# Routing three batches of a mixture-of-experts layer inside attention: the stages moved to other groups, the padding written first and by two DMA queues

### What is the reference?

```python
x = x + attn(layernorm(x))        # causal; scores = QK/sqrt(8) + lam * (tanh(Q) J) tanh(K), softmax, V, Wo
x = x + moe_top1(layernorm(x))    # argmax of x @ router_w.T picks one of 8 experts per token
x = x + state_space(layernorm(x))
x = x + moe_top2(layernorm(x))
# an expert: down(silu(gate(x)) * up(x)), 128 -> 352 -> 128
```

### Which lines change?

In attention, the 12 hosted tiles are handled as eight (batches 0 and 1) and four (batch 2). The eight tiles' statistics move to turn 11, their Newton steps to turn 12 and their normalising to turn 13. Batch 2's statistics and Newton steps stand in turn 14 behind the last maxima's split (`maximum_parts`, in turn 14 at unit 1) instead of ahead of it. Transposes, copies and logits are spread over turns 14 and 15, one batch at a time; the ranks move from unit 8 to unit 9 of turn 15. The Newton steps exist twice, on 8 columns and on 4.

In `region_ffn`, GpSimd writes its row constants and the padding tile ahead of the hosted tiles' remaining scatters instead of behind them, and the eight padding stores are split between the queues of SyncE and ScalarE, in both mixtures.

```diff
@@ -396,22 +396,30 @@
 
             def host(t, i):
 
-                if (t, i) == (LAST - 3, 0):
-                    dve.wait_ge(*misc_read(misc_turn("out", w.n // TT - 1)))
+                n = w.n // TT
+                if (t, i) == (LAST - 6, 7):
+                    dve.wait_ge(*misc_read(misc_turn("out", n - 2)))
                     dve.wait_ge(stacked, all_stacked)
+                    R.stats_of(dve, w, x_sb, link, 0, w.n - TT)
+                if (t, i) == (LAST - 5, 7):
+                    R.rstd_by_newton(dve, w, link, 0, w.n - TT)
+                if (t, i) == (LAST - 4, 2):
                     dve.wait_ge(lo_ready, 4 * B)
-                    R.stats_of(dve, w, x_sb, link)
-                    R.rstd_by_newton(dve, w, link)
+                    R.normalise(dve, w, x_sb, 0, w.n - TT)
+                if (t, i) == (LAST - 3, 2):
+                    dve.wait_ge(*misc_read(misc_turn("out", n - 1)))
+                    R.stats_of(dve, w, x_sb, link, w.n - TT, w.n)
+                    R.rstd_by_newton(dve, w, link, w.n - TT, w.n)
                 if (t, i) == (LAST - 3, 6):
-                    R.normalise(dve, w, x_sb)
-                if (t, i) == (LAST - 2, 0):
-                    for n in range(w.n // TT):
-                        dve.wait_ge(R.turns, n + 1)
-                        nc.vector.tensor_copy(w.xnT[:, n * S:(n + 1) * S], free_banks[:, n * S:(n + 1) * S]
+                    R.normalise(dve, w, x_sb, w.n - TT, w.n)
+                for k, at in enumerate(((LAST - 3, 4), (LAST - 3, 7), (LAST - 2, 0))):
+                    if (t, i) == at:
+                        dve.wait_ge(R.turns, k + 1)
+                        nc.vector.tensor_copy(w.xnT[:, k * S:(k + 1) * S], free_banks[:, k * S:(k + 1) * S]
                                               ).then_inc(R.xnT_ready, 1)
                 if (t, i) == (LAST - 2, 3):
                     dve.wait_ge(later_in, 32)
-                    dve.wait_ge(R.logits, w.n // TT)
+                    dve.wait_ge(R.logits, n)
                     R.choose(dve, w, routed, link)
                 if (t, i) == (LAST - 2, 6):
                     R.place(dve, w, ranked, link, False)
@@ -673,16 +681,16 @@
 
             def host(t, u):
 
-                for n, at in enumerate(((LAST - 3, 9), (LAST - 2, 0), (LAST - 2, 1))):
+                for n, at in enumerate(((LAST - 3, 4), (LAST - 3, 6), (LAST - 2, 0))):
                     if (t, u) == at:
                         pe.wait_ge(mx_read, MX_UNITS * NQ)
                         R.turn(pe, w, free_banks, TT * n, TT * (n + 1))
-                for n, at in enumerate(((LAST - 2, 3), (LAST - 2, 4), (LAST - 2, 5))):
+                for n, at in enumerate(((LAST - 3, 8), (LAST - 2, 1), (LAST - 2, 3))):
                     if (t, u) == at:
                         pe.wait_ge(later_in, 32)
                         pe.wait_ge(R.xnT_ready, n + 1)
                         R.logits_of(pe, w, routed, TT * n, TT * (n + 1))
-                if (t, u) == (LAST - 2, 8):
+                if (t, u) == (LAST - 2, 9):
                     pe.wait_ge(R.logits_read, 1)
                     R.ranks_of(pe, w, ranked)
@@ -818,22 +826,23 @@
         sp.dma_start(self.sorted_x[E * CAP:, :].rearrange("(k p) d -> p k d", p=P),
                      self.pad[:, E:, :]).then_inc(self.w_loaded, 16)
 
-    def fill_up(self, sp, works):
-
-        sp.wait_ge(self.placed, len(works) + 1)
-        for e in range(E):
-            row = sp.value_load(self.pad_at[0:1, e:e + 1], min_val=0, max_val=E * CAP - P)
-            sp.dma_start(self.sorted_x[bass.ds(row, P), :], self.pad[:, e, :]).then_inc(self.w_loaded, 16)
+    def fill_up(self, eng, works, experts):
+
+        eng.wait_ge(self.consts_ready, self.numbered(works[-1]) + 2)
+        eng.wait_ge(self.placed, len(works) + 1)
+        for e in experts:
+            row = eng.value_load(self.pad_at[0:1, e:e + 1], min_val=0, max_val=E * CAP - P)
+            eng.dma_start(self.sorted_x[bass.ds(row, P), :], self.pad[:, e, :]).then_inc(self.w_loaded, 16)
...
+    def stats_of(self, dve, w, x_sb, link, t0, t1):
+
+        for t in range(t0, t1):
             last = self.nc.vector.bn_stats(w.stats[:, t, :], x_sb[:, w.first + t, :])
         link(last)
-        for t in range(w.n):
+        for t in range(t0, t1):
             self.nc.vector.bn_aggr(w.mv[:, t, :], w.stats[:, t, :]).then_inc(self.mv_ready, 1)
...
+    def rstd_by_newton(self, dve, w, link, t0, t1):
+
+        nc, var, y, t, bits = self.nc, w.std[:, t0:t1], w.rstd[:, t0:t1], w.pos_f[:, t0:t1], w.pos[:, t0:t1]
+        dve.wait_ge(self.mv_ready, w.first + t1)
+        link(nc.vector.tensor_scalar(var, w.mv[:, t0:t1, 1], EPS, None, ALU.add))
+        link(nc.vector.tensor_scalar(bits, var.bitcast(U32), 1, None, ALU.logical_shift_right))
+        link(nc.vector.tensor_copy(t, bits))
+        link(nc.vector.tensor_scalar(y.bitcast(U32), t, -1.0, float(0x5f3759df), ALU.mult, ALU.add))
+        link(nc.vector.tensor_scalar(var, var, -0.5, None, ALU.mult))
         for _ in range(4):
-            link(nc.vector.tensor_tensor(t[:], y[:], y[:], ALU.mult))
-            link(nc.vector.tensor_tensor(t[:], t[:], var[:], ALU.mult))
-            link(nc.vector.scalar_tensor_tensor(out=y[:], in0=t[:], scalar=1.5, in1=y[:], op0=ALU.add, op1=ALU.mult))
-
-    def normalise(self, dve, w, x_sb):
-
-        for t in range(w.n):
+            link(nc.vector.tensor_tensor(t, y, y, ALU.mult))
+            link(nc.vector.tensor_tensor(t, t, var, ALU.mult))
+            link(nc.vector.scalar_tensor_tensor(out=y, in0=t, scalar=1.5, in1=y, op0=ALU.add, op1=ALU.mult))
...
+    def normalise(self, dve, w, x_sb, t0, t1):
+
+        for t in range(t0, t1):
             last = self.nc.vector.tensor_scalar(w.rows[:, 0, t, 0:D], x_sb[:, w.first + t, :],
                                                 w.mv[:, t, 0:1], w.rstd[:, t:t + 1], ALU.subtract, ALU.mult)
-        last.then_inc(self.xn_ready, 1)
+        last.then_inc(self.xn_ready, t1 - t0)
...
     def turn(self, pe, w, out, t0, t1):
-        pe.wait_ge(self.xn_ready, w.index + 1)
+        pe.wait_ge(self.xn_ready, w.first + t1)
...
             R.fill(sp, works)
-            R.fill_up(sp, works)
+            R.fill_up(sp, works, range(0, E, 2))
...
                 if nxt is not None:
                     R.std_of(act, nxt)
+            R.fill_up(act, works, range(1, E, 2))
             if top_k == 2:
...
 
         @block.gpsimd
         def _(pool):
-            for w, v in waiting:
-                R.scatter(pool, w, v)
             if not hosted:
                 R.constants(pool)
             for w in own:
                 R.row_constants(pool, w)
             R.pad_constants(pool, works)
+            for w, v in waiting:
+                R.scatter(pool, w, v)
             for w in own:
                 for v in range(w.KB):
                     R.scatter(pool, w, v)
```

More of the change, by code:

```diff
@@ L819, in fill @@
                      self.pad[:, E:, :]).then_inc(self.w_loaded, 16)
-    def fill_up(self, sp, works):
-        sp.wait_ge(self.placed, len(works) + 1)
-        for e in range(E):
-            row = sp.value_load(self.pad_at[0:1, e:e + 1], min_val=0, max_val=E * CAP - P)
-            sp.dma_start(self.sorted_x[bass.ds(row, P), :], self.pad[:, e, :]).then_inc(self.w_loaded, 16)
+    def fill_up(self, eng, works, experts):
[4 more added lines that the diff above has]
+            eng.dma_start(self.sorted_x[bass.ds(row, P), :], self.pad[:, e, :]).then_inc(self.w_loaded, 16)
     def weights(self, sp, A, e):
         sp.dma_start(self.w_all[:, e, :], A[f"{self.tag}_w"][:, e, :]).then_inc(self.w_loaded, 16)
-    def stats_of(self, dve, w, x_sb, link):
-        for t in range(w.n):
+    def stats_of(self, dve, w, x_sb, link, t0, t1):
+        for t in range(t0, t1):
             last = self.nc.vector.bn_stats(w.stats[:, t, :], x_sb[:, w.first + t, :])
         link(last)
-        for t in range(w.n):
+        for t in range(t0, t1):
             self.nc.vector.bn_aggr(w.mv[:, t, :], w.stats[:, t, :]).then_inc(self.mv_ready, 1)
@@ L853, in rstd_of @@
         link(self.nc.vector.reciprocal(w.rstd[:], w.std[:]))
[L855 to L863, removed]
-        for _ in range(4):
-            link(nc.vector.tensor_tensor(t[:], y[:], y[:], ALU.mult))
-            link(nc.vector.tensor_tensor(t[:], t[:], var[:], ALU.mult))
-            link(nc.vector.scalar_tensor_tensor(out=y[:], in0=t[:], scalar=1.5, in1=y[:], op0=ALU.add, op1=ALU.mult))
@@ L869, in normalise @@
-    def normalise(self, dve, w, x_sb):
-        for t in range(w.n):
+    def rstd_by_newton(self, dve, w, link, t0, t1):
[6 more added lines that the diff above has]
+        link(nc.vector.tensor_scalar(var, var, -0.5, None, ALU.mult))
+        for _ in range(4):
+            link(nc.vector.tensor_tensor(t, y, y, ALU.mult))
+            link(nc.vector.tensor_tensor(t, t, var, ALU.mult))
```

(13 more changed lines are left out.)

### Where does the old version spend its time?

How to read it: one execution, slowest core, us unless ns; L and a number is a source line. 1 busy time by engine, 2 the same in 40 slices (tenths; PEclk the granted TensorE clock), 3 DMA queues, 4 the chain that set the end, 5 groups by cost and what they waited for, 6 DMA issues and landing times. The chain is left out here.

```text
span 758.1 us, 13548 instructions
## 1 busy us (share of the span) xinstructions
PE 577.6 (76%) x4424; PEld 441.6 (58%) x4424; DVE 507.4 (67%) x1021; ACT 375.3 (50%) x766; POOL 348.7 (46%) x326
## 2 busy tenths in 40 slices
PE   2288999999996616992879989989979530599990
PEld 0145556556553516991367777777867420599990
DVE  7467777686684244654289889889899782255653
ACT  2114666665653403441869767787756210244442
POOL 6205022060000362553198788777784277255551
PEclk9998999999996757996989999999999655699996
DMA  2704014031000091212131231331330722122216
GB/s 89 195 10 154 17 43 129 3 121 50 2 3 2 25 328 49 64 49 66 58 110 58 85 98 42 93 93 41 113 104 9 267 65 75 50 59 64 60 46 176
DMA packets 52265, 59.96 MB, mean 79 GB/s; under 512 B 6032, under 2 KB 39632, under 8 KB 52208
## 3 DMA queue, kind: packets, MB, share of 16 engines
q1 hardware_dynamic: 47808, 50.70, 21.9%
q0 software_dynamic: 4160, 8.37, 3.3%
q10 hardware_dynamic: 240, 0.20, 0.1%
HBM read 35.94 MB, written 10.51 MB: 61 GB/s over the span
## 5 line engine op out<-in xcount | busy, mean ns | idle before, releaser
L1555 POOL TENSOR_TENSOR m_inflow<-m_dx,m_b_all 128x1024 f32<-128x1024 f32 x64 | 152.1, 2404 | 55.4 <-DVE m_state L1518 21.7
L1518 DVE TENSOR_TENSOR_SCAN m_state<-m_decay,m_inflow 128x1024 f32<-128x1024 f32 x64 | 145.2, 2280 | 17.9 <-POOL m_inflow L1555 7.4
L1741 PEld LDWEIGHTS m_z<-pack_later_f,m_state 128*128 128x128 f32 x1024 | 125.3, 195 | 38.9 <-issue 25.0
L1741 PE MATMUL m_z<-pack_later_f,m_state 128*128 128x128 f32 x1024 | 128.2, 279 | 11.8 <-DVE x_sb L1507 6.5
L362 DVE TENSOR_REDUCE a_row_max<-a_mx 128x2 f32<-128x256 f32 (+3 forms) x128 | 102.4, 820 | 49.5 <-PE a_mx L671 49.1
L526 ACT ACTIVATE a_probs<-a_st 128x512 f32<-128x512 f32 x160 | 92.1, 596 | 83.2 <-PE a_st L643 80.9
L1672 ACT ACTIVATE m_decay<-m_rate,m_a_neg 128x511 f32<-128x511 f32 x128 | 83.5, 693 | 21.4 <-DVE m_state L1518 21.2
L669 PE MATMUL a_mx<-a_KA,a_QA 96*128 96x128 bf16 (+3 forms) x256 | 68.0, 319 | 17.6 <-DMA a_QA<-a_parts 13.6
L641 PE MATMUL a_st<-a_QA,a_KA 99*128 99x512 bf16 (+3 forms) x256 | 69.1, 316 | 5.1 <-ACT a_probs L526 5.0
L1126 DVE TENSOR_TENSOR f_hid<-f_sg,f_p_u 128x384 f32<-128x384 f32 x62 | 34.4, 554 | 54.1 <-PE f_p_u L1287 53.3
L1237 POOL DMA_INDIRECT f1r_pair_y<-f_y,f_pair x39 | 39.8, 1020 | 39.8 <-ACT f_y L1189 39.4
(11 more groups left out here) (252 smaller groups left out, 1083.7 us busy)
## 6 DMA issues: line engine op xcount, KB each, us to landing
m_b_all<-m_b_kept SPq DMA_DIRECT2D x64, 256.0 KB, 3.2
a_QA<-a_parts SPq DMA_DIRECT2D x44, 128.0 KB
a_KA<-a_parts SPq DMA_DIRECT2D x44, 128.0 KB
f0r_w_all<-in_f_w SPq DMA_DIRECT2D x8, 576.0 KB
f1r_w_all<-in_f_w SPq DMA_DIRECT2D x8, 576.0 KB, 7.3
f_xs<-f1r_sorted_x SPq DMA_DIRECT2D x39, 66.0 KB, 1.9
f_back<-f1r_pair_y SPq DMA_DIRECT2D x8, 256.0 KB, 4.6
f_xs<-f0r_sorted_x SPq DMA_DIRECT2D x23, 66.0 KB, 1.9
```

The source lines that it names most:

```text
L1518: nc.vector.tensor_tensor_scan(state[:, i % 3, :, :].rearrange("p h t -> p (h t)"), decay[:, i % 2, :, :].rearrange("p h t -> p (h t)"), i ...
L1555: nc.gpsimd.tensor_tensor(inflow[:, k, :, :], dx[:, b % 2, :, :], b_all[:, k, :] .rearrange("p (o t) -> p o t", o=1) .broadcast_to([P, HAL ...
L1741: last = mm(z[:, i % 2, t * P:(t + 1) * P], state[:, i % 3, half, t * P:(t + 1) * P], w_out[:, half, :], start=(half == 0), stop=(half == ...
```

### What were the times without the change?

| | |
|---|---|
| time, median of 3 runs | 758.47 us (757.47 to 759.65) |
| profiled execution's own time | 759.91 us |
| its span | 758.1 us |
| granted TensorE clock, mean | 0.894 |
| TensorE busy (matmul) | 577.6 us, 76% |
| VectorE busy | 507.4 us, 67% |
| ScalarE busy | 375.3 us, 50% |
| GpSimd busy | 348.7 us, 46% |
| attention | from the start to 263.55 us of the span |
| first mixture's routing after it | 264.1 to 287.72 us, where the first tile is loaded |

### What did the forecast say?

The prediction took a VectorE chain in attention's turns 14 and 15, and SyncE's queue behind the first mixture's routing, as bounds. It summed 758.5 - 7.5 - 5 = 746 us, range 741 to 752.

### Faster or slower?

Change in run time: -1.0%.

The changed kernel takes 751.36 us (median of 4 runs, 750.70 to 751.70) against 759.06 us beside it: a ratio of 0.9900, 95% interval 0.9881 to 0.9919. It is faster by 7.7 us. In a second comparison it took 752.53 us against 760.00 us (0.9904, 0.9871 to 0.9936). The profiled execution took 751.19 us.

What follows compares the result with a forecast made beforehand.

Steps and rivals of the forecast that it cites:

- Both waits of turn 14 go: Attention, turn 14: TensorE's waits of 4.97 us (split of the last maxima) and 2.56 us (twelve tiles normalised) both vanish.
- the slow clock behind them: Attention, after turn 14's waits: part of TensorE's slow clock from 223 to 254 us goes, about 2 us gained.
- The charge for the pulled-ahead work: Attention, turns 11 to 13: some 8 us of added VectorE work meets about 3 us idle per turn; 2 us charged.
- The routing behind attention: First mixture: four padding stores per queue take half of 8.53 us; the first tile's load can start 5 us earlier.
- the next bound: First mixture: GpSimd's last scatter, at 279.66 us, plus some 2 us landing, lets the load start at about 282.5 us.
- The padding tile first: First mixture's routing: the padding tile's memset no longer falls on a cast, which took 1.88 us instead of about 0.2.
- The second mixture gains nothing: Second mixture: padding is issued by 631.2 us, but the first load waits for scatters until 649.66 us; no gain.
- The sum: Whole kernel: 758.5 us less 7.5 us in attention and 5 us in the routing behind it gives 746 us.
- the first term's 2 us extra: Attention, turn 14: the term is the two waits and the slow clock, put at 9.5 us; 11.5 us were gained.

### Why was the prediction right, and where its sum was not?

**The outcome.** Forecast were 746 us in a range of 741 to 752 and a faster kernel; measured were 751.36 us, 7.7 us less than before, near the range's upper end. That it lay inside was in part luck: when it was measured again, the same kernel took 752.53 us, and two of the sum's terms were off by more than 3 us each. The main cause of the gain is attention: with the routing behind it put back as it was, the kernel still took 753.86 us, 5.3 us less than the 759.16 us beside it. It gains because TensorE no longer waits 4.97 and 2.56 us in turn 14 and therefore keeps its clock.

**Both waits of turn 14 go: right, and the gain was larger than put.** They and the slow clock behind them were put at 9.5 us. In the trace, turn 13 up to the last maxima's split lost 6.76 us and the stretch from there to the weights' issue another 4.74 us, 11.5 us together. The granted clock was 0.50 from 231.3 to 240.2 us before, and is 1.00 from 226.8 to 246 us after: with no long wait, TensorE stays at 2.4 GHz there. One stretch of each trace, before and changed (busy time and count of PE, PEld, DVE, ACT, POOL, then granted clock, DMA share, GB/s):

```profile
231.30:240.20 8.90, 5.58 (x29) 3.27 (x30) 3.62 (x14) 4.30 (x8) 0.00 (x0) 0.50 0.00 1
```

```profile
231.00:240.00 9.00, 8.47 (x90) 5.70 (x87) 4.69 (x16) 5.49 (x11) 0.00 (x0) 1.00 0.02 4
```

**The charge for the pulled-ahead work: the first term that was mis-sized.** The prediction said that of 8 us of VectorE's work in turns 11 to 13 all but 2 us would fit into its idle time of about 3 us per turn. Turns 11 and 12 became 2.08 and 3.41 us longer, 5.5 us, nearly the full length of the 2.3 us of statistics and the 3.4 us of Newton steps. The idle time was there, but not at unit 7: ahead of the last maxima the two engines work in step through two PSUM buffers, and TensorE waited 1.92 and 3.24 us for the maxima. The idle time lies behind the maxima's split, at unit 2, while TensorE makes the weighted values. With the statistics and the Newton steps moved to unit 2 of the same turns, turn 11 took 10.88 us instead of 12.87, and the kernel 747.81 us against 752.53 us for the changed kernel beside it (750.75 us when it was first measured, against 751.36 us not beside it). The normalising, which the change itself put at unit 2 of turn 13, takes 2.13 us there, and turn 13 still takes 10.03 us, as long as in the kernel with nothing pulled ahead. Pulling ahead as such was right: with the maxima first but all twelve tiles left in turn 14, and their transposes and logits where they were, TensorE waited 4.18 us for them, fell to half clock, and the kernel took 754.74 us.

**The routing behind attention: the step that failed.** The prediction read 8.53 us of padding issue on one queue as the bound, halved it by the second queue, and put the first tile's load 5 us earlier. From the weights' first issue to that load it was 23.62 us before and is 22.35 us after, 1.3 us less; in a second trace of the changed kernel it was 23.36 us, 0.3 us less. The reading of the kernel before was right: its padding's issue ended at 285.67 us, the DMA engines were nearly free from 282 us on, and the load came 2.05 us behind the issue. Its trace shows it (two stretches, of which the last three columns are granted clock, DMA share and GB/s; then SyncE's own wait: for what, us in total, times, longest):

```profile
278.00:282.00 4.00, 0.00 (x0) 0.00 (x0) 1.42 (x7) 0.00 (x0) 2.01 (x3) 0.50 1.09 290
282.00:288.00 6.00, 0.00 (x0) 0.00 (x0) 0.00 (x0) 0.00 (x0) 0.00 (x0) 0.50 0.20 53
```

```profile
SPq L1035 <- DMA f0r_sorted_x<-f0r_pad: 1.2, 1, 1.2
```

What failed is the next bound. The prediction took it to be GpSimd's last scatter plus a landing of some 2 us, but in the trace before the scatters of this region already took 5.1 and 5.4 us to land (medians), with the DMA engines at a share of 1.0. In the changed kernel the padding and the last scatters were indeed issued by 272.3 us, but the load came at 278.33 us, because the DMA engines are full of the region's own weights. The same columns for the changed kernel:

```profile
266.00:270.00 4.00, 0.00 (x0) 0.00 (x0) 3.41 (x15) 0.00 (x0) 3.08 (x4) 0.50 1.03 388
270.00:276.00 6.00, 0.00 (x0) 0.00 (x0) 0.00 (x0) 0.00 (x0) 1.12 (x2) 0.50 1.11 244
276.00:280.00 4.00, 0.00 (x0) 0.00 (x0) 1.35 (x2) 0.00 (x0) 0.00 (x0) 0.50 0.07 19
```

The share stands at 1.0 and above until 276 us. SyncE's own wait ahead of the load says the same, 5.2 us instead of 1.2:

```profile
SPq L1044 <- DMA f0r_sorted_x<-f0r_pad: 5.2, 1, 5.2
```

Padding and scatters took 6.3 to 6.9 us to land instead of the 2 us assumed. With a ninth of the weights loaded they landed in 1.8 to 2.9 us, SyncE's last wait was for the last scatter, and the load came after 17.90 us, close to the 18.4 us (264.1 to 282.5) that the prediction's own steps give: with the weights out of the way they hold. With all padding on one queue again the load came after 22.49 us, and the kernel took 751.66 us, against 752.53 us with two queues beside it: no difference outside the spread. The Trainium skill, DMA: Bandwidth & Descriptors, "Issuing engines are not separate DMA queues", says that transfers started by different engines end up on the same 16 DMA engines and that a second issuer saves only sequencer time. The trace agrees: the issue ended 3.7 us earlier with two queues and the load did not move.

**The padding tile first: right.** The cast of the routing takes 0.18 us instead of 1.88 us; with the memset behind the scatters, as before, it took 1.88 us again. The Trainium skill, SBUF — State Buffer, "Who interferes with whom", tells of a port pair that VectorE in some modes and GpSimd share, and which the one that issues first holds for its whole instruction while the other is blocked. The trace agrees that one is held for as long as the other runs: before the change the cast ended at 274.27 us and the memset at 274.23 us. It does not agree on the order: by its start times the cast came first (272.39 us against 272.49 us) and was the one held. In the load the step shows as 1.1 us: with all padding on one queue it came 22.49 us after the weights' first issue with the tile first and 23.57 us with the tile behind the scatters, in one trace each. As the changed kernel's own two traces differ by 1.0 us, that size is not settled.

**The second mixture gains nothing: right.** From its weights' issue to the first load it was 57.53 us before (592.13 to 649.66) and 57.34 us after.

**The sum.** In the trace: 11.5 us gained in attention, 5.5 us paid, 1.3 us gained behind it, 0.7 us lost in the rest, 6.6 us in all; the times say 7.7 us. The forecast 12.5 us were 9.5 less 2, plus 5: the charge was too small by 3.5 us and the routing's part too large by 3.7 us, which the first term's 2 us extra only partly made good. So the sign and the main cause were right, and two of the three terms were not.

### What carries over to other kernels?

Idle time of an engine is worth something only at the place in the turn where it lies: look up behind which operation the wait stands, and put the extra work there, not at the turn's end, where a double-buffered partner waits for the next result. Before splitting stores over a second queue, read the DMA engines' busy share between issue and landing: where it stands at 1.0, as it did here until 276 us, the stores land behind what fills it, from whichever queue they are issued. And work that is taken from a critical place can pay more than the wait it caused, where that wait had also cost TensorE its clock: here 11.5 us for 7.5 us of waits.

### What was not expected of the hardware?

A wait of about 3.2 us sometimes costs TensorE its clock and sometimes does not. In the changed kernel's second trace the clock fell right behind the wait of turn 12, in the first, after the same wait, it did not (PE rows of the timeline and the stretch of the second trace, then the stretch of the first):

```profile
215.20 0.28 PE L677 MATMUL a_mx<-a_KA,a_QA 96*128 96x256 bf16 x1 [3.23 <-DVE a_row_max L362]
...
215.64 3.58 PE L622 MATMUL a_pv<-a_probs,a_V 128*32 128x512 f32 x32
...
216.35:220.00 3.65, 3.65 (x33) 1.60 (x26) 2.92 (x14) 0.00 (x0) 0.00 (x0) 0.54 0.00 0
```

```profile
216.74:220.00 3.26, 3.26 (x45) 1.75 (x38) 3.12 (x15) 0.60 (x1) 0.00 (x0) 1.00 0.00 0
```

The weighted values took 3.58 us instead of 2.36, and turn 13 11.66 us instead of 10.03. In some executions the same instructions so took another 1.6 us. Shorter waits were followed by such a fall too: one of 1.92 us in turn 11 of the kernel with a ninth of the weights (turn 12 took 15.79 us instead of 14.12, and its own wait of 3.22 us cost nothing more), and one of 1.17 us in turn 12 of one of the two traces with the work at unit 2 (13.66 us against 12.03). In the kernel with the routing put back the clock was at 0.50 from 244 to 247 us too, behind waits of 0.35 and 0.53 us that the changed kernel has at the same place with its clock at 1.00. What decides is not shown.

The region behind attention starts 2.20 us after GpSimd's sixth hosted scatter, before the change (261.90 to 264.10 us) and after it (253.78 to 255.98 us). After it, VectorE's last addition had ended 1.19 us earlier, so the scatters set that start. In eight of the nine traces it stands 2.20 to 2.34 us behind that scatter; in the ninth, with nothing pulled ahead, the last addition ended only 0.29 us before the start and the scatter 3.45 us before it. Fewer scatters inside attention were not tried.
